# The sync engine's table: key groups in the order 0, 1, 2, 3, and the second query tile ahead of two output stores

## The edit

Two places in the sync engine's table change, for batches 1 to 7: the load of key group 1 goes from -50 to -155, and the load of query tile 1 from 360 to 200. The transfers, their sizes and their waits stay as they are; no other engine's list changes.

```diff
-    ("silu", 3): {"act": -475, "dve": -450}, ("kin", 0): {"sp": -290}, ("kin", 1): {"sp": -50}, ("kin", 2): {"sp": -130}, ("kin", 3): {"sp": -70},
+    ("silu", 3): {"act": -475, "dve": -450}, ("kin", 0): {"sp": -290}, ("kin", 1): {"sp": -155}, ("kin", 2): {"sp": -130}, ("kin", 3): {"sp": -70},
...
-    ("qin", 1): {"sp": 360}, ("dmask", 2): {"pool": -540}, ("seg", 0, 2): {"pe": -105, "act": -75}, ("seg", 1, 2): {"pe": -165, "act": -180},
+    ("qin", 1): {"sp": 200}, ("dmask", 2): {"pool": -540}, ("seg", 0, 2): {"pe": -105, "act": -75}, ("seg", 1, 2): {"pe": -165, "act": -180},
```

## What the kernel has to compute

```python
x = x + mamba2_block(layernorm(x))     # projection, causal conv of 4 taps, SSD scan with 8 heads, gate, RMS norm, out projection
x = x + xattn(layernorm(x), ctx, ctx, adj, mask)
x = x + ffn(layernorm(x))              # one of 8 experts for each position

def xattn(query, key, value, adj, mask):          # ctx is key and value
    Q, K, V = heads(query, Wq, bq), heads(key, Wk, bk), heads(value, Wv, bv)     # (8, 16, 512, 16)
    scores = einsum('bhqd,bhkd->bhqk', Q, K) / sqrt(16) + adj
    weights = softmax(where(mask == 0, -inf, scores))
    out = einsum('bhqk,bhkd->bhqd', weights, V).transpose(0, 2, 1, 3).reshape(b, s, 256)
    return out @ Wo.T + bo
```

## Where the time went without the edit

| | before |
|---|---|
| time, median of 3 runs | 1343.73 us (1340.27 to 1345.88) |
| the profiled execution's span | 1348.2 us |
| TensorE matmul busy | 1190.5 us (88%) |
| VectorE, ScalarE, GpSimd busy | 1001.0 us (74%), 778.5 us (58%), 635.0 us (47%) |
| granted clock, 440 to 470 us / 546 to 560 us | 1.00 / 0.76 |
| TensorE busy in these two stretches | 29.28 of 30.00 us / 14.00 of 14.00 us |
| key loads: issues, median us to landing | 256 of 64.0 KB, 2.2 |
| query loads: issues, median us to landing | 256 of 64.0 KB, 2.4 |

### Its profile

One profiled execution on the slowest core, in us unless ns is written; L12 is line 12 of the kernel. 1 busy time (PEld: TensorE's weight loads), 2 busy tenths in 40 slices (PEclk: granted clock), 3 DMA queues, 4 the chain that ended last, 5 costly groups with the idle time before them and its releaser, 6 DMA issues. The chain is left out here.

```text
span 1348.2 us, 29867 instructions
## 1 busy us (share of the span) xinstructions
PE 1190.5 (88%) x10284; PEld 833.2 (62%) x10284; DVE 1001.0 (74%) x2529; ACT 778.5 (58%) x1444; POOL 635.0 (47%) x554
## 2 busy tenths in 40 slices
PE   5688999899979999899989998999989998977387
PEld 2355567676757676666757665767767676755244
DVE  5767787788867887778767886888867886655386
ACT  2125577567655676557746766667545765566232
POOL 4561474346631683346532773168234663120365
PEclk9788899999988999889988999999988998899699
DMA  6043114300531033201430053104220142011511
GB/s 194 1 110 85 35 44 106 107 21 25 142 102 33 24 95 102 75 8 60 113 102 25 25 142 103 33 25 108 74 81 21 29 107 79 25 48 33 196 55 73
DMA packets 101524, 96.52 MB, mean 72 GB/s; under 512 B 17184, under 2 KB 76832, under 8 KB 100096
## 3 DMA queue, kind: packets, MB, share of 16 engines
q1 hardware_dynamic: 92912, 76.42, 19.0%
q0 software_dynamic: 6240, 17.57, 5.5%
q10 hardware_dynamic: 2224, 0.62, 0.2%
HBM read 71.49 MB, written 27.26 MB: 73 GB/s over the span
## 5 line engine op out<-in xcount | busy, mean ns | idle before, releaser
L891 ACT ACTIVATE T<-T,nmx 128x512 f32<-128x512 f32 x512 | 368.8, 724 | 249.2 <-DVE nmx L1257 245.8
L1257 DVE CUSTOM_DVE_ANT_0 T<-ps,am 128x512 f32<-128x512 f32 x512 | 346.6, 685 | 151.5 <-PE ps L680 149.6
L688 PE MATMUL pt<-ident,T 128*128 128x128 f32 x2048 | 336.4, 290 | 14.0 <-ACT PT L882 13.2
L688 PEld LDWEIGHTS pt<-ident,T 128*128 128x128 f32 x2048 | 240.2, 147 | 123.2 <-issue 93.4
L882 ACT COPY PT<-pt 128x512 f32<-128x512 f32 x352 | 201.8, 573 | 15.9 <-PE pt L688 15.2
L680 PE MATMUL ps<-k_st,q_st 64*128 64x512 f32 x512 | 135.8, 523 | 60.4 <-DMA q_st<-q_d 29.8
L1373 POOL TENSOR_TENSOR dmask<-triu,dA 128x1024 fp32r<-128x1024 f32 x64 | 132.1, 2129 | 49.7 <-DVE dA L1101 49.6
L705 PE MATMUL po<-PT,va 128*32 128x128 f32 x4096 | 140.1, 278 | 10.2 <-issue 6.2
L680 PEld LDWEIGHTS ps<-k_st,q_st 64*128 64x128 f32 x512 | 50.3, 192 | 136.4 <-issue 43.9
L1411 POOL TENSOR_TENSOR rr<-se,nhalf 128x1 f32<-128x1 f32 x32 | 22.2, 693 | 234.1 <-DVE se L1187 220.1
L705 PEld LDWEIGHTS po<-PT,va 128*32 128x32 f32 x4096 | 106.1, 110 | 33.2 <-issue 32.1
(11 more groups left out here) (212 smaller groups left out, 2030.1 us busy)
## 6 DMA issues: line engine op xcount, KB each, us to landing
k_st<-k_d SPq DMA_DIRECT2D x256, 64.0 KB, 2.2
q_st<-q_d SPq DMA_DIRECT2D x256, 64.0 KB, 2.4
am<-in_mask SPq DMA_DIRECT2D x8, 1024.0 KB, 5.4
k_d<-kp SPq DMA_DIRECT2D x32, 256.0 KB, 2.6
am<-in_adj POOLq DMA_DIRECT2D x8, 1024.0 KB, 10.6
q_d<-qp SPq DMA_DIRECT2D x128, 64.0 KB, 1.6
x_in<-in_x SPq DMA_DIRECT2D x8, 512.0 KB, 4.4
ctx_in<-in_ctxT SPq DMA_DIRECT2D x8, 512.0 KB, 4.5
```

Of the source, the lines that this page charges most:

```text
L688: ins = pe.transpose(pt[u % 2][:, kt * P:(kt + 1) * P], T[:, u % RING, kt * P:(kt + 1) * P], ident[:, :])
L891: act.activation(T[:, u % RING, :], T[:, u % RING, :], ACT.Exp, bias=nmx[:, u % RING:u % RING + 1], scale=-1.0).then_inc(sems["probs"], 1)
L1257: dve.tensor_tensor_reduce(T[:, u % RING, :], ps[(a * UNITS + u) % S_BANKS][:, :], ams[a % 2][:, qt, :], -1.0, 3e38, ALU.add, ALU.min, nmx ...
```

## Measured

Change in run time: -5.0%.

| | before | after |
|---|---|---|
| time, median of 4 runs | 1344.81 us (1340.27 to 1350.16) | 1277.57 us (1272.37 to 1279.79) |
| ratio of the times | | 0.9503, 95% interval 0.9464 to 0.9542 |
| profiled span | 1348.2 us | 1278.0 us |
| TensorE matmul busy | 1190.5 us | 1155.5 us |
| waits for keys at the scores | 28.7 us in 7 | none |

The kernel is faster by 67.2 us, 5.0%. The first line is the busy time on the page of after; the second is what is left of the earlier trace rows in the list of waits of after (us in total, times, longest us).

The account below looks back on a forecast made before the run. TensorE, busy 88% of the span, was taken as the bound. Key waits of 28.7 us and query tile waits of 9.6 us sum to 38.3 us, counted as 37 after corrections: 1344 to 1307 us, range 1294 to 1325.

Parts of the forecast that it names:

- the keys' waits: At the scores of heads 4 to 7, seven batch boundaries: key group 1, issued last, comes earlier; all 28.7 us can go.
- The query tile: Second query tile, issued behind two stores: ahead of them its 1.37 us score wait goes; seven batches at 1.4, 9.6 us.
- The fear that the query tile would hold up the output stores: Sync queue: the tile's load delays the output store and VectorE's next write; part of the strongest no-gain case, 1344 us.
- The step that failed: Two corrections, clock recovery and new waits on other engines, taken to cancel nearly: 38.3 us summed, 37 us counted on.
- the recovery of the clock: TensorE behind the key stall: the granted clock of 0.76 should recover, gaining some us in all.
- new waits on VectorE, ScalarE or GpSimd: TensorE's earlier work would meet these engines, formerly covered by the stall; no separate size, taken to nearly cancel the clock's recovery.
- lateness: Experiments' rival at the scores of heads 4 to 7: lateness costs twice whatever TensorE does; 1327 us with half fill, new order.

## Looking back

### Why the prediction missed: the keys' waits were sized right, the clock behind them was not

The main cause of the measured 67.2 us (1344.81 to 1277.57 us) is key group 1 coming before the scores that need it. Its gain has two halves: TensorE no longer idles for 28.7 us, and its matmuls, not slowed by a lowered clock behind each wait, take some 34 us less (with the keys moved alone 1190.5 to 1156.7 us busy, with both moves 1155.5). The forecast was 1307 us, with a range of 1294 to 1325: the direction was right and the gain far too small.

- **The keys' waits.** The prediction said that the sync engine issues key groups 2, 3, 1 without a pause, that group 1 is late only by its place, and that all 28.7 us can go. That was right: the waits for keys fell from 28.7 us in seven to none, and no other wait took their place. With the keys moved alone the kernel took 1285.86 us, 59 us less.

- **The query tile.** It was put at 9.6 us, seven times the 1.4 us of one boundary. The seven batches of the trace before hold only 5.4 us of such waits, so as a sum of waits the term was too large, and all waits for queries together fell by 3.9 us. That the move brought 8.3 us when added to the keys' (the difference of two medians) is luck, not a confirmation; alone it brought 19 us (1325.62 us), since with it too the matmuls took less time (1190.5 to 1178.4 us busy). The fear that the query tile would hold up the output stores behind it did not come true: in the trace of after the stores were issued at 535.88, right behind its last load, and VectorE's writes did not become a wait of TensorE.

- **The step that failed.** The prediction took the recovery of the clock ("some us in all") and new waits on VectorE, ScalarE or GpSimd to cancel nearly, and so put the two at a loss of 1.3 us together. Neither was so: the recovery was 35.0 us of busy time, more than the 32.6 us of waits that went, and no new waits worth a term came. The rows to size it were there. The granted clock behind one key wait had been read as 0.76 over 14.00 us with TensorE busy throughout; as an estimate, the missing 0.24 of 14.00 us is 3.4 us, some 24 us over seven boundaries, which would have given about 1282 us. The durations say the same. Before the change, behind a 3.55 us wait, sixteen matmul records of the scan took 3.52 us, at a granted clock of 0.66 over ten microseconds; sixteen such records took 1.89 us later in the same trace. That boundary alone ran the stretch from the scores of heads 4 and 5 to a pair of scores later in the unit order in 23.16 us (545.34 to 568.50), against 20.01 us after the change (522.58 to 542.59).

- **That it is the clock, and not lateness.** With the old order and the keys as late as before, but 3.6 us of needless matmuls in the place of each wait, the kernel took 1319.51 us, 25 us less than before, and its own matmuls took 1156.0 us, as short as with the change. In the new order the same needless work, 25.2 us, cost 21.9 us (1299.46 us): busy time is paid about once, the idle time at the keys about twice.

- **What the traces and the Trainium skill say of the clock.** The granted clock was 0.66 over ten microseconds behind the wait, and 1.00 with the wait filled. At this boundary the fall came later than the start of the work: the three groups right behind the wait, from 545.34 to 546.71, ran at their fast durations. At five of the seven boundaries it had come already: the first pair of scores took 0.79 or 0.80 us in place of 0.50. The Trainium skill, in "TensorE: Matmul & The Clock Gate", section "HAM oscillation — how this bites in real kernels", describes a kernel that waits for a DMA in each tile of its loop, so that the clock is throttled in the wait and the next work starts cold, every time. This case's traces agree on the pattern, and at two of seven boundaries not on the cold start.

What stays open: the two parts alone gain 59 and 19 us but only 67 us together. Busy time does not fall a second time (1156.7 us with the keys alone, 1155.5 us with both), so what overlaps is the clock's part. It overlaps behind the second query tile. In the ten microseconds around the step-size matmuls that follow that tile's first scores, the granted clock, as a mean of batches 1 to 6, was 0.72 before, 0.83 with the keys moved alone, and 0.89 both with the query tile moved alone and with both moved. So the keys' move had raised the clock there too, although the waits for that tile stayed nearly as long (4.6 us in these batches before, 4.2 us with the keys moved alone). Why it did was not tested.

### What to carry to other kernels

Where one engine bounds the time, look at what follows each of its idle times, not only at their length: compare the duration of the same matmuls behind a wait and away from it, and the granted clock of both stretches. Here a microsecond of idle at a late load cost more than one: about two for the keys (59 us for 28.7 us of waits), 3.6 for the second query tile moved alone (19 us for 5.4) and 1.5 for the first (16.7 us for 11.1). These are means, not a rule for each wait: with the second query tile moved alone, one key wait of 2.76 us was followed by a granted clock of 1.00 over the next ten microseconds. So load order in the queue, and the place of the small operation that feeds a load, were worth more than their waits: moving the split of the first query tile ahead of six of VectorE's steps took a further 16.7 us (1260.83 us). Filling a wait with needless matmuls tells the two costs apart, if the fill is shorter than the wait.

### What the runs showed of the hardware that was not expected

The clock also falls with no idle time ahead of it. In the kernel with the change, TensorE was busy for 37.58 of the 37.60 us from 514.00 to 551.60; behind the narrow matmuls of the step-size projection (128 x 8, sixteen records, 1.91 us) the granted clock was 0.51 from 551.60 to 555.00, its lower level of 1.2 GHz, and back at full behind that. The columns are: stretch, its length, busy time and count of PE, PEld, DVE, ACT and POOL, granted clock, share of the DMA engines, GB/s; the second stretch overlaps the end of the first:

```profile
549.00:552.00 3.00, 3.00 (x25) 2.75 (x25) 3.00 (x9) 1.50 (x3) 0.00 (x0) 0.92 0.01 3
551.60:555.00 3.40, 3.40 (x16) 2.63 (x16) 1.22 (x7) 2.03 (x7) 0.00 (x0) 0.51 0.00 0
555.00:560.00 5.00, 5.00 (x48) 3.62 (x50) 4.18 (x16) 3.17 (x7) 1.47 (x3) 1.00 0.00 0
```

Six such groups in this trace had no wait close ahead of them: the clock fell behind three (this one, and those at 410 and 686 us) and stayed at 1.00 behind the other three. That the narrow matmuls cause it was not tried. A float32 matmul of 128 x 512 leaves two records, 0.88 us of busy time together, so that a count of records is not a count of matmuls: 56 needless matmuls left 112 records and took 49.2 us.
